# Gate logits, softmax, mixing and output projection as one pipeline over the tiles

### What is the reference?

```python
def stats(p):
    m = p.mean(-1, keepdims=True)
    r = jnp.sqrt(jnp.clip((p * p).mean(-1, keepdims=True), 1e-08))
    mx = p.max(-1, keepdims=True)
    return jnp.concatenate([jnp.broadcast_to(m, p.shape), jnp.broadcast_to(r, p.shape), jnp.broadcast_to(mx, p.shape)], -1)
...
branches = [_fir(v, fir_s), _fir(v, fir_l), delta_o, v]
head_in = jnp.concatenate([hb] + [stats(p) for p in branches] + list(branches), -1)
hmid = jax.nn.gelu(head_in @ W1 + b1, approximate=False)
logits = hmid @ W2 + b2
w = jax.nn.softmax(logits / t, -1)
w = jnp.maximum(w, floor)
w = w / w.sum(-1, keepdims=True)
o = sum((w[..., i:i + 1] * branches[i] for i in range(4)))
o = o * jax.lax.rsqrt((o * o).mean(-1, keepdims=True) + 1e-05) * onorm_w
...
x = x + ga * (o.reshape(b, l, NH * DV) @ Wo)
h = _layernorm(x, axis=-1) * (1 + cb) + sb
x = x + gb * ffn(h)          # gate logits h @ gate_w, sinkhorn, top tokens of each expert, experts
```

### What was edited?

One function takes the place of three stages. A tile's branches are loaded once into a ring of 14 and stay until mixing has read them. The lags of a step are HEAD 4 (statistics, transposes), GATE 8 (hidden layer), GATE + 4 (softmax by groups of four tiles), MIX 13, OUT 20 (norm and projection), NORM 24. Square roots and reciprocals run by groups of four tiles. The factor `ga` is multiplied into the projection's weights (`wob`), `temp` into `W2`, and the second norm's scale and shift move to the evictions of the transposes, as scale and bias per channel, here and in `route`. The weighted sum of the branches becomes two adds. In `route` the transposes of a turn are issued before the matmuls of the turn before.

```diff
-def gate_logits(K):
-def gate_weights(K):
-def mix(K):
+def gate_and_mix(K):
...
+    T, GW, GT = TILES, P, 4
+    NGR = T // GT
+    RB, RT = 14, 6
+    HEAD, GATE, MIX, OUT, NORM = 4, 8, 13, 20, 24
+    STEPS = T + NORM + 5
...
         pM = K.ps(st, "pM", [P, 2, H, P])
+        pI = K.ps(st, "pI", [P, GT, P])
+        pSL = K.ps(st, "pSL", [P, 512])
+        pOH = K.ps(st, "pOH", [P, 2, C])
+        pWg = K.ps(st, "pWg", [P, 512])
+        pS, pL, pO, pH2, pW = pSL[:, 0:P], pSL[:, P:P + GT * NG], pOH[:, 0, :], pOH[:, 1, :], pWg[:, 0:C]
+        pg = pWg[:, C:C + GT * NE]
...
+            for u in range(STEPS):
+                if (t := tile(u, NORM + 1)) is not None:
+                    after(act, s_th, t)
+                    after(act, s_gm, t, 2)
+                    for k in range(KT):
+                        i = act.activation(h2T[:, t % 2, k, :], pH2[:, k * P:(k + 1) * P], ACT.Identity,
+                                           bias=K.scT2[:, t // TPB, 0, k:k + 1], scale=K.scT2[:, t // TPB, 1, k:k + 1])
+                    i.then_inc(s_eh.sem, 1)
...
+                if (t := tile(u, HEAD)) is not None:
+                    for k in range(2):
+                        act.wait_ge(s_tx.sem, s_tx.at(t, k + 1))
+                        after(act, s_m1, t, RT)
+                        act.activation(bT5[:, t % RT, k, :, :], pX[:, k, :, :], ACT.Copy).then_inc(s_ex.sem, 1)
...
+                if (t := tile(u, OUT)) is not None:
+                    after(act, s_to, t)
+                    after(act, s_wm, t, 2)
+                    act.activation(oT[:, t % 2, :, :].rearrange("p k t -> p (k t)"), pO, ACT.Copy).then_inc(s_eo.sem, 1)
+                if (t := tile(u, GATE)) is not None:
+                    after(act, s_ad, t)
+                    act.activation(hm[:, t % 3, :, :], hm[:, t % 3, :, :], ACT.Gelu, bias=b1[:, 0:1]).then_inc(s_ge.sem, 1)
...
+            for u in range(STEPS):
...
+                if (t := tile(u, HEAD)) is not None:
+                    landed(dve, s_ld, t)
+                    after(dve, s_ts, t // GT, 2)
+                    dve.tensor_reduce(stt[:, t // GT % 2, t % GT, 1, :], groups(t), AX, ALU.max).then_inc(s_mx.sem, 1)
...
+                if (t := tile(u, OUT)) is not None:
+                    after(dve, s_rc, t // GT)
+                    after(dve, s_to, t, 2)
+                    dve.tensor_tensor(on[:, t % 2, :].rearrange("p (h d) -> p h d", h=H),
+                                      mixed[:, t % 10, :].rearrange("p (h d) -> p h d", h=H),
+                                      rr[:, t // GT % 3, t % GT, :].unsqueeze(2).broadcast_to([P, H, D]), ALU.mult).then_inc(s_on.sem, 1)
...
+                if (t := tile(u, GATE)) is not None:
                     after(dve, s_m1, t)
+                    after(dve, s_eh1, t // GT)
+                    after(dve, s_l, t, 3)
+                    dve.tensor_tensor(hm[:, t % 3, :, :], pM[:, t % 2, :, :],
+                                      hid[:, t // GT % 2, t % GT, :].unsqueeze(1).broadcast_to([P, H, P]), ALU.add).then_inc(s_ad.sem, 1)
+                if (t := tile(u, HEAD)) is not None:
                     after(dve, s_sq, t)
+                    dve.tensor_reduce(stt[:, t // GT % 2, t % GT, 0, :], sq[:, t % 2, :, :], AX, ALU.add).then_inc(s_sm.sem, 1)
+                if (t := tile(u, MIX)) is not None:
+                    after(dve, s_pr, t)
+                    after(dve, s_mix, t, 2)
+                    dve.tensor_tensor(two[:, t % 2, :, :, :].rearrange("p h n d -> p (h n d)"),
+                                      pr[:, t % 2, 0, :, :, :].rearrange("p h n d -> p (h n d)"),
+                                      pr[:, t % 2, 1, :, :, :].rearrange("p h n d -> p (h n d)"), ALU.add).then_inc(s_two.sem, 1)
+                    after(dve, s_on, t, 10)
+                    after(dve, s_two, t)
+                    dve.tensor_tensor(mixed[:, t % 10, :].rearrange("p (h d) -> p h d", h=H), two[:, t % 2, :, 0, :],
+                                      two[:, t % 2, :, 1, :], ALU.add).then_inc(s_mix.sem, 1)
+                if (t := tile(u, OUT)) is not None:
+                    after(dve, s_wm, t)
+                    landed(dve, s_xt, t)
+                    if t >= 8:
+                        landed(dve, s_x2o, t - 8)
+                    after(dve, s_h, t, 8)
+                    dve.tensor_tensor(x2[:, t % 8, :], pW, xt[:, t % 4, :], ALU.add).then_inc(s_x2.sem, 1)
+                if (t := tile(u, MIX + 1)) is not None:
+                    after(dve, s_ms, t)
+                    dve.tensor_reduce(rr[:, t // GT % 3, t % GT, :], msq[:, t % 2, :].rearrange("p (h d) -> p h d", h=H),
+                                      AX, ALU.add).then_inc(s_rs.sem, 1)
...
+            for u in range(STEPS):
+                if (t := tile(u, NORM + 2)) is not None:
+                    after(pe, s_eh, t)
+                    latest(s_x2, u - 1 - OUT, T)
+                    after(pe, s_g, t // GT, 1)
+                    for k in range(KT):
+                        i = pe.matmul(pg[:, t % GT * NE:(t % GT + 1) * NE], h2T[:, t % 2, k, :], gw[:, k, :],
+                                      start=(k == 0), stop=(k == KT - 1))
+                    i.then_inc(s_gm.sem, 1)
+                if (t := tile(u, HEAD)) is not None:
+                    landed(pe, s_ld, t)
+                    for k in range(2):
+                        if t:
+                            pe.wait_ge(s_ex.sem, s_ex.at(t - 1, k + 1))
+                        for h in range(H):
+                            i = pe.transpose(pX[:, k, h, :], br[:, t % RB, k, h, :, :].rearrange("p n d -> p (n d)"), K.ident[:, :])
+                        i.then_inc(s_tx.sem, 1)
...
+                if (t := tile(u, OUT)) is not None:
+                    after(pe, s_on, t)
+                    latest(s_eo, t - 1, T)
+                    latest(s_eh, u - 1 - NORM, T)
+                    for k in range(KT):
+                        i = pe.transpose(pO[:, k * P:(k + 1) * P], on[:, t % 2, k * P:(k + 1) * P], K.ident[:, :])
+                    i.then_inc(s_to.sem, 1)
+                if (t := tile(u, GATE)) is not None:
                     after(pe, s_ex, t)
                     after(pe, s_ad, t, 2)
                     for k in range(2):
+                        i = pe.matmul(pM[:, t % 2, :, :], w1b[:, k, :], bT5[:, t % RT, k, :, :], start=(k == 0), stop=False,
+                                      skip_group_check=True)
+                if (t := tile(u, OUT)) is not None:
+                    after(pe, s_eo, t)
+                    latest(s_x2, t - 1, T)
+                    latest(s_g, (u - NORM - 5) // GT, NGR)
+                    for k in range(KT):
+                        i = pe.matmul(pW, oT[:, t % 2, k, :], wob[:, t // TPB, k, :], start=(k == 0), stop=(k == KT - 1))
+                    i.then_inc(s_wm.sem, 1)
+                if (t := tile(u, GATE)) is not None:
+                    g, r = t // GT, slice(t % GT * 2 * NG, (t % GT + 1) * 2 * NG)
+                    after(pe, s_es, g)
                     for h in range(H):
+                        i = pe.matmul(pM[:, t % 2, h, :], wst[r, h, :], sT[r, g % 2, :], start=False, stop=True,
+                                      skip_group_check=True, tile_position=(t % GT * 2 * NG, 0))
                     i.then_inc(s_m1.sem, 1)
...
+                    if (r := turn(u, 0, R)) is not None:
+                        t = w * R + r
+                        landed(pe, s_ga, t)
+                        after(pe, s_ev, t, 2)
+                        for k in range(KT):
+                            i = pe.transpose(pT8[:, t % 2, k * P:(k + 1) * P], hg[:, t % 4, k * P:(k + 1) * P], K.ident[:, :])
+                        i.then_inc(s_tr.sem, 1)
                     if (r := turn(u, 1, R)) is not None:
                         t = w * R + r
                         after(pe, s_ev, t)
@@ -1712,13 +1724,6 @@
                             i = pe.matmul(pE8[:, t % 2, 0:C], hgT[:, t % 4, k * P:(k + 1) * P], exw[:, k, t % NE, :],
...
-                    if (r := turn(u, 0, R)) is not None:
-                        t = w * R + r
-                        landed(pe, s_ga, t)
-                        after(pe, s_ev, t, 2)
-                        for k in range(KT):
-                            i = pe.transpose(pT8[:, t % 2, k * P:(k + 1) * P], hg[:, t % 4, k * P:(k + 1) * P], K.ident[:, :])
-                        i.then_inc(s_tr.sem, 1)
...
-                    act.activation(hgT[:, t % 4, :], pT8[:, t % 2, 0:C], ACT.Copy).then_inc(s_ev.sem, 1)
+                    b = t % R // NE
+                    for k in range(KT):
+                        i = act.activation(hgT[:, t % 4, k * P:(k + 1) * P], pT8[:, t % 2, k * P:(k + 1) * P], ACT.Identity,
+                                           bias=K.scT2[:, b, 0, k:k + 1], scale=K.scT2[:, b, 1, k:k + 1])
+                    i.then_inc(s_ev.sem, 1)
```

(175 more changed lines are left out.)

439 lines of the change are left out of this document (131 added, 308 removed).

### What did one profiled run look like?

The page is one execution under the profiler, slowest core; times in us unless marked ns, Lnnn a source line. Parts: engine busy times, 40 slices in busy tenths (PEclk is TensorE's granted clock), DMA queues, the critical chain, the costliest instruction groups (busy, mean ns, idle before and its releaser), DMA issues. The chain is left out here.

```text
span 2362.0 us, 46137 instructions
## 1 busy us (share of the span) xinstructions
PE 1523.0 (64%) x17690; PEld 1090.3 (46%) x17690; DVE 1662.2 (70%) x3109; ACT 814.2 (34%) x1709; POOL 694.5 (29%) x566
## 2 busy tenths in 40 slices
PE   3788788841743899898699999378777500061610
PEld 1455445421742677676477777245555300040400
DVE  3788888846993555554477777599999799992045
ACT  0566666621211222221277777322222100030300
POOL 0245544440000000000233333145555100555456
PEclk8888899865875555555699999655555555595865
DMA  6344444469756544451455554255555110040478
GB/s 111 103 141 150 143 135 143 152 112 217 174 142 192 134 117 131 121 136 44 112 126 127 128 124 112 65 167 182 180 183 176 55 36 0 0 126 18 121 194 259
DMA packets 507816, 300.69 MB, mean 127 GB/s; under 512 B 253680, under 2 KB 490384, under 8 KB 507088
## 3 DMA queue, kind: packets, MB, share of 16 engines
q1 hardware_dynamic: 471632, 260.48, 40.2%
q0 software_dynamic: 8416, 21.28, 3.1%
q10 hardware_dynamic: 27552, 16.00, 2.9%
HBM read 184.91 MB, written 112.72 MB: 126 GB/s over the span
## 5 line engine op out<-in xcount | busy, mean ns | idle before, releaser
L449 DVE SCALAR_TENSOR_TENSOR acc<-proj,cw,acc 128x512 f32<-128x512 f32 x288 | 271.2, 942 | 61.8 <-ACT acc L413 53.8
L1177 POOL TENSOR_TENSOR sq<-br 128x1024 f32<-128x1024 f32 x64 | 121.2, 1894 | 635.7 <-DMA ht<-hT_d 635.7
L516 PE MATMUL pP<-hT,wqkv 128*128 128x512 f32 x384 | 219.1, 700 | 65.7 <-ACT acc L413 51.1
L940 DVE SCALAR_TENSOR_TENSOR xx<-pU,nrk,kv 128x128 f32<-128x128 f32 x256 | 78.0, 346 | 178.5 <-PE pU L999 175.3
L803 PE MATMUL pf<-vwin,band 128*96 128x88 f32 x512 | 79.3, 333 | 93.1 <-DMA band<-taps_d 93.1
L1384 POOL TENSOR_TENSOR pr<-br,weight 128x1024 f32<-128x1024 f32 x64 | 123.7, 1934 | 51.2 <-DMA br<-qkv_d 50.9
L516 PEld LDWEIGHTS pP<-hT,wqkv 128*128 128x128 f32 x384 | 75.1, 217 | 133.0 <-ACT acc L413 57.5
L918 ACT ACTIVATE ui<-pU 128x128 f32<-128x128 f32 x128 | 35.5, 278 | 287.8 <-PE pU L1010 287.8
L1491 PE MATMUL pW<-wo,oT 128*128 128x256 f32 x256 | 131.2, 668 | 0.4 <-ACT oT L1401 0.3
L1233 PE MATMUL pM<-bT,w1b 128*128 128x512 f32 x256 | 125.5, 612 | 0.0
L1461 DVE TENSOR_REDUCE mix<-pr 128x256 f32<-128x1024 f32 x64 | 122.9, 1920 | 3.6 <-POOL pr L1384 3.6
(11 more groups left out here) (227 smaller groups left out, 4113.9 us busy)
## 6 DMA issues: line engine op xcount, KB each, us to landing
br<-qkv_d SPq DMA_DIRECT2D x256, 128.0 KB, 2.5
qkv_d<-tm SPq DMA_DIRECT2D x48, 512.0 KB, 3.0
qk_d<-sil SPq DMA_DIRECT2D x32, 512.0 KB, 3.9
kv<-qkv_d SPq DMA_DIRECT2D x128, 128.0 KB, 3.1
br<-fir_d SPq DMA_DIRECT2D x128, 128.0 KB, 2.7
br<-delta_d SPq DMA_DIRECT2D x128, 128.0 KB, 2.7
xw<-in_x SPq DMA_DIRECT2D x16, 512.0 KB, 4.8
hT_d<-hT SPq DMA_DIRECT2D x16, 512.0 KB, 4.4
```

Of the source, the lines that this page charges most:

```text
L449: dve.scalar_tensor_tensor(acc[:, m % 2, :], proj[:, m, at:at + WIN], cw[:, m, tap:tap + 1], acc[:, m % 2, :], ALU.mult, ALU.add).then_inc ...
L516: i = pe.matmul(pP[:, m % 2, :], wqkv[:, k, m // 2, (m % 2) * P:(m % 2 + 1) * P], hT[:, t % 2, k, :], start=(k == 0), stop=(k == KT - 1))
L940: i = dve.scalar_tensor_tensor(xx[:, t % 2, n, :, x, :], sums(n)[:, :, x, :], K.nrk[:, t, h:h + 1], values, ALU.mult, ALU.add)
L1177: pool.tensor_tensor(sq[:, t % 4, :, :], groups(t % 4), groups(t % 4), ALU.mult).then_inc(s_sq.sem, 1)
```

### How long did it take before?

| | |
|---|---|
| median of 3 runs | 2358.71 us (2356.38 to 2364.56) |
| the profiled execution: its time, its span | 2363.86 us, 2362.0 us |
| busy, of the span: TensorE, VectorE, ScalarE, GpSimd | 64%, 70%, 34%, 29% |
| first load of `gate_logits`, first `pr`, last expert gates of `mix` | 1122 us, 1521 us, 1864 us |
| ScalarE, table loads of `gate_logits` | 123 of 1283 ns |
| VectorE `on`, bn_stats, bn_aggr, `x2`, sum of `msq` (mean of one) | 432, 420, 174, 414, 408 ns |
| VectorE sum over the four branches in `mix` (mean of one) | 1920 ns |
| GpSimd `sq`, `pr` (mean of one) | 1894, 1934 ns |
| TensorE in `mix` at half clock, a tile: `pO` two transposes, `pW` four matmuls | 0.69 us, 2.05 us |
| TensorE in `gate_logits` at full clock: eight transposes of the same size as `pO`'s | 1.09 us |

### What was predicted before the run?

VectorE and TensorE taking turns bound the new stage: 52 full steps (536 us) plus weights, heads, partial steps and ends reach 1827 us from 1122, against 1864 before; with routing's 5 us, 2325 us predicted, 2265 to 2395 (8 in 10).

### What happened to the run time?

New time over old: 1.1473, so slower.

The changed kernel takes 2708.16 us (median of 4 runs, 2700.8 to 2712.65) against 2359.39 us before: ratio 1.1473, 95% interval 1.144 to 1.1505.

| stretch in the trace | before, us | after, us | difference |
|---|---|---|---|
| start to first load of the gate | 1122.5 | 1117.4 | -5.1 |
| first load of the gate to last expert gates | 741.0 | 1019.4 | +278.4 |
| expert gates to start of routing (`keyv`) | 44.5 | 44.3 | -0.2 |
| start of routing to the read of `won` | 355.3 | 429.3 | +74.0 |
| from there to the end | 98.7 | 100.5 | +1.8 |

What follows compares the result with a forecast made beforehand.

Steps and rivals of the forecast that it cites:

- The turns: In the fused gate and mixing stage, VectorE and TensorE work alternately, so a full step takes 10.3 us, no better than 5.27 + 5.06.
- First wrong term: TensorE's share of a fused-stage step: pO 0.25, pM 1.9, pW half that, statistics 1.1, handing over 0.2; 4.4 us.
- the strongest way to lose: In the fused stage, gaps in TensorE's work keep its clock at half: steps 12.5 us, kernel about 2440 us; slower 0.21.
- Second wrong term: In VectorE's 5.5 us share of a fused-stage step, the new 512-wide add was taken as equal to `hm`, near 0.67 us.
- Third wrong term: Small VectorE operations by groups of four tiles in the fused stage add 0.4 us a step.
- Fourth wrong term: In routing, `hgT` becomes two activations on a serial chain, some 5 us more.

### Why was the prediction wrong?

The forecast was 2325 us, a gain of 1.4%; the kernel took 2708 us, 14.7% more than before.

**Main cause.** In the new stage VectorE and TensorE take turns. VectorE's addition `hm` waits for the statistics matmuls near the end of TensorE's step, and behind `hm` stand the sums, the mixing adds and `x2`, for which TensorE waits before it goes on to its next step. VectorE is idle for 349 us before `hm`. With the five lines of `hm` moved to the end of the step, and nothing else, the kernel takes 2394 us: 314 of the 349 us by which it had become longer are gone, and the mean distance from `hm` to `hm` falls from 14.1 to 9.25 us.

**The turns were foreseen, and rightly sized by themselves.** The forecast put one turn of each engine at 10.3 us, about the 5.27 + 5.06 us a tile of the two stages before. (Two slips in it change nothing: its list of VectorE's operations adds up to 5.3 us, not 5.5, and the two stages took 741 us, not 745.) With three matmuls that nobody needs put into TensorE's wait, and with the second mixing add done as a reduce, a step with pM at the full level was 10.5 us long, and the mean 11.0. So the overlay brings no gain in this order; that step held.

**First wrong term: TensorE's share, put at 4.4 us, at the full clock.** It was 7.5 us in an ordinary step, one without the work by groups of four tiles (VectorE's wait from 1713.64, the end of `on`, to 1721.15 us). TensorE waits 4.55 us of such a step for `x2`, and afterwards it runs at the half level, 1.2 GHz, until pM is nearly through: eight transposes take 1.95 us against 1.09 before, pM 3.23 against 1.96. The forecast also let TensorE's part begin with pO, released by `on`, and left out what stands before it, the expert gates (pg), pX and pL. These can start only after `x2`, and at the half level they last so long that pO starts 1.8 us after `on` has ended; the loop runs over `x2` and pg. With the wait filled and the reduce in place, pL ended before `on` and pO waited 0.42 us for `on`, as forecast. Three such matmuls alone raised the clock from 0.69 to 0.88 and more and took 133 us off. The forecast named the half clock, but only as the strongest way to lose, and at 12.5 us a step; it is what this order produces. The page "TensorE: Matmul & The Clock Gate" of the Trainium skill, in Part 1 under "What's actually happening", says that "the default state is throttled, and activity releases the throttle"; by that rule a wait in every step can cost clock, and the trace agrees, with 0.69 in the stage.

**Second wrong term: the new adds, priced by their size.** VectorE's share was 7.2 us (from `hm` at 1706.44 to the end of `on` at 1713.64) against 5.5, and 1.5 us of that is one 256-wide add that took 1.93 us for 0.43. It begins while GpSimd squares the branches, and ends 0.3 us after that. GpSimd is set off by the sum just before the adds, so this happens in nearly every step (the median of the 64 adds is 1.93 us). The same sum as a reduce with one SBUF input took 0.69 us, and the kernel 80 us less. The page "SBUF — State Buffer" of the Trainium skill, section "Who interferes with whom", states that a VectorE instruction with two SBUF inputs contends with a GpSimd instruction that reads SBUF, and that `tensor_reduce` never does on trn2; the trace agrees, with 1.93 us against 0.69.

**Third wrong term: group steps.** Small operations by groups of four were put at 0.4 us a step. The step that carries them is 19.5 us long against 14.7 to 15.9, about 1.1 us a step, since roots, exponentials and table loads of ScalarE stand between VectorE's operations there. With `hm` last it is 15.2 us against 7.0, about 2 us a step, so there it is the largest thing left. This was read from the traces and not tried by itself.

Together the full steps took 15.5 us (52 of them, from 1248.9 to 2055.5 us) for 10.3. That is 270 of the 314 us by which the stage, 1019 us long, passed its forecast of 705; the other 44 lie in filling and emptying the pipe.

**Fourth wrong term: routing, put at 5 us and measured at 74.** The mechanism was right: two activations in place of one copy on the chain of matmuls, `eo`, `hgT`, matmuls. The length was not: 0.80 us for 0.38, and with the longer turn TensorE stayed at 0.50 of its clock where it had been at 0.97, so that a turn went from 1.97 to 3.34 us. At the half level the turn with one copy had been 2.97 us, so about 0.4 us of the 1.37 is the eviction and 1.0 the clock. With one copy put back, and the new order of transposes and matmuls kept, the kernel took 2631 us and the routing lost nothing. Whether the split into two or the scale and bias per channel makes the eviction longer was not tried.

**Both together.** With `hm` last and one copy in routing the kernel took 2326.8 us, ratio 0.9882 (0.9851 to 0.9913). The fused stage is then 718 us long against 741 before. This kernel leaves the second norm's scale and shift out of the experts' input, so what a kernel with them would take is not shown. That its time is near the forecast of 2325 us is chance: its step is another one, without the turns that the forecast counted.

### What carries over to other kernels?

When stages are laid over each other, write down for each pair of engines which operation of a step releases which, and put the work that waits for nothing between the release and the wait; here the place of five lines was worth 314 of 2708 us. Price TensorE's part at the clock that the new waits will leave it, not at the clock of the stage it comes from. Price an operation by what runs beside it too: an add of two SBUF inputs next to GpSimd cost 1.93 us, the reduce that does the same 0.69.

### What did the runs show of the hardware that was not expected?

- Adding 2.7 us of useless matmuls to each step made the mean step 2.1 us shorter (14.1 to 12.0 us), while the granted clock rose from 0.69 to 0.88 and 0.95.
- A collision between VectorE and GpSimd moves on when one victim is taken away: with `mix` as a reduce, `on` went from a median of 416 to 756 ns.
- In a serial chain, 0.42 us more of eviction per turn cost 1.37 us, because the clock did not rise any more (0.50 where it had been 0.97).
- Two 128-wide activations with scale and bias per partition take 454 ns each, against 377 ns for one 256-wide copy.
